# Cross-attention opening and softmax shift: GpSimd's low parts ahead of its comparisons, the shift by one matmul and eight row transfers a batch

### What is the reference?

```python
def _L0_xattn_ref(src, dst, mask, Wq, Wk, Wv, Wo, rel_bias):   # src 16x1601x256, dst 16x64x256, 16 heads of 16
    q = (dst @ Wq.T).reshape(B, T_q, H, D_K)
    k = (src @ Wk.T).reshape(B, T_k, H, D_K)
    v = (src @ Wv.T).reshape(B, T_k, H, D_K)
    scores = jnp.einsum('bqhd,bkhd->bhqk', q, k)
    scores = scores + rel_bias[:, rp_bucket][None]
    scores = jnp.where(mask, scores, -1000000000.0)
    attn = jax.nn.softmax(scores, axis=-1)
    out = jnp.einsum('bhqk,bkhd->bqhd', attn, v).reshape(B, T_q, H * D_K)
    return out @ Wo.T

x = x + _L0_xattn_ref(ctx_1024, _layernorm(x), mask, ...)
x = x + _L0_attn_ref(_layernorm(x), W_attn, W_proj)
x = x + _L0_ffn_ref(_layernorm(x), ...)
```

### What was edited?

Three parts. (1) S becomes one matmul that transposes the 8 columns of cm into 8 rows of a bank, one ScalarE copy of these 8x128 into a tile `shift`, and eight DMA transfers of one row (512 bytes) each on SyncE's queue into q2; the scores wait for the transfers. (2) In GpSimd's opening list the low part of chunk 3 comes ahead of near(0), the query's low part waits for the normalized rows, and the next batch's query comes ahead of near(1); the fourth query piece stands after four maxima of chunk 3. (3) VectorE's reciprocal writes into oN, and the tile oR is gone.

```diff
@@ -97,7 +97,7 @@
     q2 = sb("q2", [P, 2, HG, 4 * TQ], F32R)
     pT = sb("pT", [P, PTR, H * TQ], F32)
     oT = sb("oT", [P, DM], F32)
-    oR = sb("oR", [P, DM], F32)
+    shift = sb("shift", [PAIRS, P], F32R)
     oN = sb("oN", [P, HG, 2 * TQ], F32)
     s["identr"] = sb("identr", [P, P], F32R)
     s["head_rows"] = sb("head_rows", [P, 4], F32)
@@ -178,7 +178,7 @@
             if len(CHUNKS[c]) > 2:
                 yield (j, c, "V", 1), 1.0
             yield from (((j, c, "A", p), 0.8) for p in range(4, PAIRS))
-        yield from (((j, 0, "S", i), 0.6) for i in range(2))
+        yield (j, 0, "S", 0), 0.3
 
     def maxima(c):
         return [(0, c, "A", p) for p in range(PAIRS)]
@@ -196,8 +196,8 @@
     lead = ([K0, K1, TURN[0], V0, QUERY[0]] + NEARK + [K10, K11, ("mask", 0)]
             + mixed([V10, V11, NEARQ[0], K20, NEARQ[1], V20, NEARQ[2], K21, NEARQ[3]], maxima(1))
             + mixed([V21, K30, V30, K31, V31, TURN[1], TURN[2], QUERY[1]], maxima(2))
-            + mixed([QUERY[2], TURN[3], TURN[4], QUERY[3]], maxima(0)) + mixed([QUERY[4]], maxima(3)))
-    SHIFT = [(0, 0, "S", i) for i in range(2)]
+            + mixed([QUERY[2], TURN[3], TURN[4], QUERY[3]], maxima(0)) + maxima(3)[0:4] + QUERY[4:5] + maxima(3)[4:8])
+    SHIFT = [(0, 0, "S", 0)]
     ahead = [use for use in lead if len(use) == 2]
 
     FIRST, LAST = -LEAD, NKT * B + 5
@@ -223,7 +223,7 @@
 
         use = order[n]
         i = count[use]
-        return {"K": (k_lo, 2 * i + 2), "V": (v_out, i + 1), "A": (maxed, i + 1), "S": (shift_out, i + 1),
+        return {"K": (k_lo, 2 * i + 2), "V": (v_out, i + 1), "A": (maxed, i + 1), "S": (shift_staged, i + 1),
                 "D": (r_out, i + 1), "Y": (y_out, i + 1)}[use[2]]
 
     def bank(n):
@@ -390,9 +390,7 @@
             if j == 0:
                 pe.wait_ge(identr_ready, 1)
             pe.wait_ge(cm_ready, j + 1)
-            for z, p in enumerate((0, 1, 4, 5) if i == 0 else (2, 3, 6, 7)):
-                mm = pe.matmul(bank(n)[:, z * P:z * P + P], cm[:, p:p + 1].to_broadcast([P, P]), s["identr"][:, :],
-                               start=True, stop=True, skip_group_check=True)
+            mm = pe.matmul(bank(n)[0:PAIRS, 0:P], cm[:, :], s["identr"][:, :], start=True, stop=True, skip_group_check=True)
         elif kind == "D":
             if j == 0:
                 pe.wait_ge(ld_rest, 16 * 5)
@@ -412,7 +410,7 @@
             pe.wait_ge(k2_set, 4)
         if t == 0 and half == 0:
             pe.wait_ge(ql_ready, b + 1)
-            pe.wait_ge(shift_out, 2 * b + 2)
+            pe.wait_ge(shift_in, 128 * (b + 1))
         if t % 2 == 0 and half == 0:
             pe.wait_ge(k2_in[at], 32 * ((units - 1) // K2R + 1))
         u = 2 * g + half
@@ -470,11 +468,9 @@
                            bank(n)[0:kw, 0:len(ts) * DM].rearrange("p (t h e) -> p t h e", t=len(ts), e=DK),
                            ACT.Copy).then_inc(v_out, 1)
         elif kind == "S":
-            row = slice(64 - 64 * i, 65 - 64 * i)
-            if i == 0:
-                act.wait_ge(ql_ready, j + 1)
-            act.activation(q2[row, par, i:HG:2, :], bank(n)[row, :].rearrange("p (a f) -> p a f", a=2), ACT.Copy)\
-               .then_inc(shift_out, 1)
+            if j:
+                act.wait_ge(shift_in, 128 * j)
+            act.activation(shift[:, :], bank(n)[0:PAIRS, 0:P], ACT.Copy).then_inc(shift_staged, 1)
 
     def act_exp(act, g, half):
         b, t = batch_tile(g)
@@ -510,19 +506,19 @@
             v.wait_ge(work_full, n + 1)
             bias = near[:, i, :] if c == 0 else mneg[:, par, k0:k0 + w]
             v.tensor_tensor_reduce(bank(n)[:, 0:w], bank(n)[:, 0:w], bias, 1.0, -3e38, ALU.add, ALU.max,
-                                   mx[:, par, i, c:c + 1]).then_inc(maxed, 1)
+                                   mx[:, par, PAIR_ROW[i], c:c + 1]).then_inc(maxed, 1)
             if c == NC - 1 and i == PAIRS - 1:
                 v.wait_ge(maxed, 8 * NC * (j + 1))
-                at_least(v, shift_out, 2 * j)
+                at_least(v, shift_staged, j)
                 v.tensor_reduce(cm[:, :], mx[:, par, :, :], AX.X, ALU.max, negate=True).then_inc(cm_ready, 1)
         elif kind == "D":
             v.wait_ge(work_full, n + 1)
-            v.reciprocal(oR[:, :], bank(n)[:, 0:DM]).then_inc(r_out, 1)
-            v.wait_ge(r_out, j + 1)
+            rows = oN[:, :, par * TQ:par * TQ + TQ]
             if j >= 2 and j % 2 == 0:
                 v.wait_ge(work_full, place[(j - 1, 0, "Y", 0)] + 1)
-            v.tensor_tensor(oN[:, :, par * TQ:par * TQ + TQ], oT[:, :].rearrange("p (g q) -> p g q", g=HG),
-                            oR[:, :].rearrange("p (g q) -> p g q", g=HG), ALU.mult).then_inc(o_norm, 1)
+            v.reciprocal(rows, bank(n)[:, 0:DM].rearrange("p (g q) -> p g q", g=HG)).then_inc(r_out, 1)
+            v.wait_ge(r_out, j + 1)
+            v.tensor_tensor(rows, oT[:, :].rearrange("p (g q) -> p g q", g=HG), rows, ALU.mult).then_inc(o_norm, 1)
         elif kind == "Y":
             v.wait_ge(work_full, n + 1)
             v.tensor_tensor(x1[:, j // 2, :], bank(n)[:, 0:DM], x1[:, j // 2, :], ALU.add).then_inc(y_out, 1)
@@ -641,6 +637,18 @@
         for r in range(2):
             for i in range(2):
                 sp.dma_start(s["q_store"].ap()[64 * r:64 * r + 64, i:HG:2, cols], qD[64 * i:64 * i + 64, 0:2, cols]).then_inc(q_stored, 16)
+
+
+    PAIR_ROW = [4 * (p // 2 % 2) + 2 * (p // 4) + p % 2 for p in range(PAIRS)]
+
+    def sp_shift(sp, j):
+
+        sp.wait_ge(ql_ready, j + 1)
+        sp.wait_ge(shift_staged, j + 1)
+        for p in range(PAIRS):
+            row = slice(64, 65) if p // 2 % 2 == 0 else slice(0, 1)
+            sp.dma_start(q2[row, j % 2, p // 2, p % 2 * P:p % 2 * P + P].bitcast(F32),
+                         shift[PAIR_ROW[p]:PAIR_ROW[p] + 1, :].bitcast(F32)).then_inc(shift_in, 16)
 
     def cross_sp(sp, loads):
         x_rows = d["x"].rearrange("(n p) f -> p n f", p=P)
@@ -681,6 +689,9 @@
             for x in splits(g):
                 if x + 1 < B * NC:
                     sp_chunk(sp, x + 1)
+            for use in slots[g]:
+                if use[2] == "S":
+                    sp_shift(sp, use[0])
 
     def cross_pool(pool):
         pool.memset(qh[:, QR - 1, :, :].bitcast(F32), 0.0).then_inc(blank_set, 1)
@@ -696,8 +707,9 @@
         pool_mask(pool, 0)
         pool_query_hi(pool, 0)
         pool_split(pool, 2)
+        pool_split(pool, 3)
         pool_near(pool, 0)
-        pool_split(pool, 3)
+        pool.wait_ge(xn_ready, NT)
         pool_query_lo(pool, 0)
         pool.wait_ge(ql_ready, 1)
         for i in range(2):
@@ -705,8 +717,8 @@
             pool.wait_ge(k2_set, i + 3)
         pool_split(pool, 4)
         pool_mask(pool, 1)
+        pool_query_hi(pool, 1)
         pool_near(pool, 1)
-        pool_query_hi(pool, 1)
         pool.wait_ge(pro_full, len(ahead))
         pool.memset(V[1][:, :, :, DK:DK + 1], 1.0).then_inc(ones_set, 1)
         for g in range(FIRST, NKT * B):
```

More of the change, by code:

```diff
@@ L160, in cross_attention @@
     k_hi, k_lo, v_out, maxed = sem("k_hi"), sem("k_lo"), sem("v_out"), sem("maxed")
-    shift_out, r_out, y_out = sem("shift_out"), sem("r_out"), sem("y_out")
+    shift_staged, shift_in, r_out, y_out = sem("shift_staged"), sem("shift_in"), sem("r_out"), sem("y_out")
     mneg_ready, near_ready = sem("mneg_ready"), sem("near_ready")
```

### What does the profiler show before the change?

How to read it: one execution, slowest core, us unless ns; L and a number is a source line. 1 busy time by engine, 2 the same in 40 slices (tenths; PEclk the granted TensorE clock), 3 DMA queues, 4 the chain that set the end, 5 groups by cost and what they waited for, 6 DMA issues and landing times.

```text
span 1326.0 us, 35964 instructions
## 1 busy us (share of the span) xinstructions
PE 1280.7 (97%) x14430; PEld 1107.6 (84%) x14430; DVE 969.7 (73%) x2499; ACT 823.0 (62%) x1549; POOL 639.5 (48%) x507
## 2 busy tenths in 40 slices
PE   9699999999999999999999999979999999999997
PEld 8488988988988898898898887768788888888885
DVE  7766677677676667757767754779888888888888
ACT  6267767767767767777777676756544444444443
POOL 4553333442443434333344213643376777777764
PEclk9899999999999999999999999999999999999999
DMA  5243233223223323323322235100101101110000
GB/s 171 60 120 79 68 79 86 75 65 85 77 71 92 76 72 85 79 68 80 86 73 66 68 76 168 67 1 1 64 1 64 65 22 43 65 64 1 1 1 32
DMA packets 72101, 86.73 MB, mean 65 GB/s; under 512 B 19600, under 2 KB 59264, under 8 KB 70656
## 3 DMA queue, kind: packets, MB, share of 16 engines
q1 hardware_dynamic: 71568, 84.31, 23.4%
q10 hardware_dynamic: 368, 0.14, 0.0%
HBM read 55.04 MB, written 3.15 MB: 44 GB/s over the span
## 4 chain that ended last, share of the span: by engine, by line
PE 79%; DVE 9%; issue 5%; POOL 4%; ACT 3%; POOLq 0%; ACTq 0%; DVEq 0%
PE ps L1865 12%; PE ps L1832 11%; PE ps L372 11%; PE ps L381 8%; PE ps L438 8%; PE ps L387 7%; PE ps L423 7%; PE ps L424 6%; DVE kHL L503 3%; POOL f_acc L1691 1%; ACT kHL L463 1%; PE ps L394 1%; DVE ps L512 1%; PE ps L1844 1%; PE ps L404 1%
## 5 line engine op out<-in xcount | busy, mean ns | idle before, releaser
L491 ACT ACTIVATE pT<-ps,mcols 128x512 f32<-128x512 f32 (+1 forms) x416 | 309.1, 775 | 96.6 <-PE ps L424 55.9
L557 POOL TENSOR_TENSOR cL<-ctx,cH 128x1024 fp32r<-128x1024 f32 (+2 forms) x63 | 120.6, 1914 | 425.9 <-ACT cH L450 425.9
L503 DVE TENSOR_TENSOR kHL<-ps,kHL 64x512 fp32r<-64x512 f32 (+2 forms) x256 | 146.7, 573 | 176.2 <-ACT kHL L463 171.6
L512 DVE CUSTOM_DVE_ANT_0 ps<-ps,mneg 128x512 f32<-128x512 f32 (+1 forms) x384 | 231.7, 650 | 34.9 <-PE ps L387 32.4
L423 PE MATMUL ps<-qh,kHL 128*128 128x256 f32 (+1 forms) x832 | 220.1, 287 | 0.1
L424 PE MATMUL ps<-q,k 128*128 128x256 f32 (+1 forms) x832 | 215.4, 282 | 0.0
L387 PE MATMUL ps<-kHL,qh 128*128 128x512 f32 (+2 forms) x512 | 176.0, 375 | 9.2 <-issue 3.7
L1737 ACT ACTIVATE f_part<-ps,f_gate 128x256 f32<-128x256 f32 x256 | 107.4, 471 | 110.9 <-PE ps L1865 99.1
L1757 DVE SCALAR_TENSOR_TENSOR f_vh<-ps,f_gate,f_vh 128x128 f32<-128x128 f32 x448 | 157.3, 351 | 20.5
L1691 POOL TENSOR_TENSOR f_acc<-f_acc,f_part 128x512 f32<-128x512 f32 x128 | 165.5, 1293 | 13.8 <-ACT f_part L1737 13.7
L463 ACT ACTIVATE kHL<-ps 64x512 fp32r<-64x512 f32 (+2 forms) x256 | 127.5, 498 | 57.4 <-PE ps L372 52.9
(11 more groups left out here) (214 smaller groups left out, 2852.9 us busy)
## 6 DMA issues: line engine op xcount, KB each, us to landing
k<-kHL SPq DMA_DIRECT2D x192, 128.0 KB, 2.4
ctx<-in_ctxT SPq DMA_DIRECT2D x32, 512.0 KB, 4.5
vraw<-in_vw SPq DMA_DIRECT2D x8, 1024.0 KB, 5.2
oraw<-in_ow SPq DMA_DIRECT2D x8, 1024.0 KB, 7.8
ctx<-in_ctxT SPq DMA_DIRECT2D x16, 321.0 KB, 3.4
ctx<-in_ctxT SPq DMA_DIRECT2D x16, 256.0 KB, 3.7
m<-in_mask SPq DMA_DIRECT2D x16, 200.1 KB, 4.4
qkw<-in_qkT SPq DMA_DIRECT2D x1, 2048.0 KB, 7.7
```

The lines of the kernel that those rows point to most:

```text
L491: act.activation(pT[0:kw, g % PTR, c], psS[0:kw, u % 3, :], ACT.Exp, bias=s["mcols"][0:kw, 1, t, b:b + 1], scale=s["mcols"][0:kw, 0, t, b: ...
L503: v.tensor_tensor(kHL[par][other, 2 * i + g, k0:k0 + w], bank(n)[rows, 0:w], kHL[par][rows, 2 * i + g, k0:k0 + w].bitcast(F32), ALU.subtra ...
L512: v.tensor_tensor_reduce(bank(n)[:, 0:w], bank(n)[:, 0:w], bias, 1.0, -3e38, ALU.add, ALU.max, mx[:, par, i, c:c + 1]).then_inc(maxed, 1)
```

### What were the times without the change?

| | before |
|---|---|
| median of 3 runs | 1330.42 us (1326.41 to 1333.34) |
| profiled execution, its own time | 1327.74 us |
| its span | 1326.0 us |
| TensorE matmul busy | 1280.7 us, 97% |
| VectorE busy | 969.7 us, 73% |
| ScalarE busy | 823.0 us, 62% |
| GpSimd busy | 639.5 us, 48% |
| TensorE's share of the chain that ended last | 79% |
| matmul idle until GpSimd's cL (L557) | 5.4 us, once |
| matmul idle until VectorE's maxima (L512) | 3.5 + 0.7 us |

### Did it help?

The kernel now needs 6.0% more time.

The changed kernel takes 1408.85 us (median of 4 runs, 1408.1 to 1410.5) against 1330.62 us before (median of 4 runs); the ratio is 1.060, 95% interval 1.0568 to 1.0632. It is 78 us slower. The profiled execution took 1408.1 us, its span is 1406.3 us.

A forecast was written before the change was run, and what follows sets the result against it. TensorE was taken as the limit in the cross-attention's slots. From 1330.4 us, a net 3 us off for the opening and 3 us off for the slots gave about 1324.5 us, between 1314 and 1341.

The forecast's parts named there:

- The opening gains about 4.5 us of TensorE's wait for GpSimd: Opening: chunk 3's low part can be ready before near(0) starts, removing about 4.5 us of TensorE's wait; net -3 us.
- The 1.5 us that I gave back: Opening: the first shift's detour over eight transfers, with the query stores queued behind it on SyncE, costs 1.5 us.
- One matmul for eight saves 0.77 us a batch: Cross-attention slots: one 0.11 us matmul replaces eight shift matmuls, saving 0.77 us a batch, 11.5 us over 15 batches.
- The key copies stand behind the rows and TensorE waits 0.55 us a batch: Slots, SyncE's queue: next batch's keys land at +7.7, TensorE comes at +7.15; some 0.55 us a batch, 8 us in all.
- the strongest way to the slower side: Slots: rows at 0.65 us each, keys at +8.9, TensorE waits 1.75 us a batch; about 1342 us; slower by over 0.5%: 0.25.
- ScalarE's shorter copy and VectorE's reciprocal in place lie off the path: Slots: these two edits were claimed to lie off the path; no size was given.

The follow-up runs named there:

- the old places: The changed kernel with the shift's share in the placing of uses put back from 0.3 to 1.2, eight transfers kept: 1384.08 us, ratio 1.0421.

### Why was the prediction wrong?

Forecast was 1324.5 us, a small gain; measured were 1408.85 us, 78 us slower. **The main cause is the place of the shift's eight row transfers in SyncE's in-order program, ahead of the copies of the next batch's first keys.** TensorE's first score matmul of a batch waited 48.1 us in sum, 3.2 us in the mean of 15 batches, for keys whose copies could not be issued before the rows. With the same eight transfers put behind the key copies, and nothing else changed, the kernel took 1356.8 us, and with four transfers in place of eight, still ahead of the key copies, 1353.1 us. A second cause is that the shift's smaller share in the list that places TensorE's work moved other work to other places: with that share alone put back the changed kernel took 1384.1 us, with the share put back and four transfers 1322.0 us, with the share put back and the eight transfers behind the key copies 1327.2 us. Even the best of these is no better than the new opening with the old shift, 1321.2 us.

Point by point:

- *The opening gains about 4.5 us of TensorE's wait for GpSimd.* Right in mechanism, small in size: waits of 5.4 and 0.8 us for GpSimd went. With the opening's edits alone on the old kernel the time fell by 6.8 us (ratio 0.9948, 0.9936 to 0.9961). The 1.5 us that I gave back because the first shift now goes through eight transfers were 2.5: its matmul came 6.4 us sooner than before the change, the first scores only 3.9 us, since TensorE stood 5.3 us for the transfers.
- *One matmul for eight saves 0.77 us a batch.* Right, as busy time. With four transfers and the old places TensorE's matmuls were busy 12.7 us less than with the opening alone, which is 0.79 us for each of 16 batches.
- *The key copies stand behind the rows and TensorE waits 0.55 us a batch.* The mechanism was right and this term was mis-sized six times: 3.2 us. A row took the queue 0.62 to 0.76 us where 0.5 was taken from a load at a quiet place of the program, and the keys' copies were issued 1.0 to 2.1 us later than forecast. In the batch at 272 us they were issued 5.7 us behind the shift's matmul, not 4.65, and landed at 8.8, not 7.7; TensorE was ready after 6.65, not 7.15, and 0.25 us passed from the landing to its start. That is a wait of 2.4 us where 0.55 was forecast, and the other batches have 2.4 to 3.6. The last has 6.0: without work for a next batch TensorE was ready after 3.4.
- *What I had as the strongest way to the slower side* took a row at 0.65 us and gave 1342 us. It had about the right price of a row and still missed 67 us, mainly because two steps were not in the sum at all.
- *First missing step: the clock.* In the batch at 272 us TensorE idled 2.4 us; more than 1 us after the idle time its granted clock fell to the lower of its two levels and was 0.57 over 4 us, which is about 1.7 us more. Seven more batches lost the same, six about twice as much, and one, with a wait of 2.44 us, nothing. In the slots the clock was 0.95 in the mean, before 1.00. The matmuls were busy 16.9 us longer although the single matmul had saved some 12.7, so the lower clock cost about 30 us, an estimate from these two numbers. With four transfers, and with the keys first, it was 0.99 in the mean. Going from eight transfers to four took 30.5 us of idle time off TensorE's matmuls and 21.5 us of busy time as well. The Trainium skill, page "TensorE: Matmul & The Clock Gate", section "HAM oscillation — how this bites in real kernels", tells of a matmul loop that waits for DMA in each round and starts the next one at the lower clock; by that section the price of a wait is more than its length. The trace agrees in 14 of 15 batches, though in eight of them the first matmuls behind the wait still ran at the higher clock.
- *Second missing step: the places.* The diff also changes the shift's share in the list that places the uses, from 1.2 in two pieces to 0.3. I read that line as bookkeeping. It moves other uses of a batch to other places, and four effects can be seen. The last maximum came behind the 64 value matmuls (1.0 us) and straight ahead of the shift, whose matmul then waited 0.96 us for VectorE, 14.5 us in sum. TensorE came to the first scores half a microsecond sooner after the shift, which is that much more of a wait for keys (with the share put back it needed 7.2 us again). A matmul of the maxima came too close behind the projection of its keys and started 0.1 us after VectorE had finished their low part: 6.7 us of idle time in sum, 13.8 us once four transfers let TensorE come in time, and at most 5.5 us with the share put back as well. And VectorE's multiply of the output with its reciprocal fell together with GpSimd's low parts, and took 2.04 us where it had taken 0.75; no wait of TensorE shows that this cost time (0.6 us, once, before and after). With the share put back the first went, the others shrank or went, and the time fell by 24.8 us; it fell by 29.6 us where the keys went first (1356.8 to 1327.2), and by 31.1 us with four transfers (1353.1 to 1322.0).
- *ScalarE's shorter copy and VectorE's reciprocal in place lie off the path.* For ScalarE nothing speaks against it: it was busy 805.6 us of the span, 823.0 before, and no wait of TensorE for it grew by more than 0.3 us. For VectorE the writing in place did no harm: with the share put back its reciprocal took 1.75 us and its multiply about 0.75 us, as before the change. The multiply's time went up by the change's placing, not by its edit.

The sum from the traces: 63.4 us more of matmul idle time (48.1 for keys, 14.5 for cm, the rest the first shift and smaller waits less what the opening won) and 16.9 us more of matmul busy time (the lower clock, less 12.7 saved) make the 80.3 us by which the span grew. How the gain of the old places divides into its effects stays open: they were only put back together.

### What carries over to other kernels?

A transfer that waits for fresh data blocks all that stands behind it in its engine's program: before putting it there, look which copy of the next stage comes next in that queue and when it was issued until now, and put it behind, or merge its pieces, since the queue here was paid by the transfer and not by the byte. A wait of TensorE of a few microseconds at every stage can cost its length and then again as lower clock: here 1.7 us or more behind 14 of 15 waits of 2.4 to 6.0 us. A weight in a placing list is a change of the whole schedule: when a piece is merged or made cheaper, put the new order of the instructions beside the old before costing anything.

### What did the runs show of the hardware?

The price of one transfer on SyncE's queue was nearly the same for 512 bytes (0.62 to 0.76 us a row, in the mean of eight), for two rows of 512 bytes (0.62 to 0.71, in the mean of four) and for a key copy of 128 KB (0.67, as 1.33 for the two behind the rows in the batch at 272 us).

VectorE's multiply with both inputs in SBUF took 0.42 us at its shortest, about 0.75 us in 14 of 16 batches of the kernel before and about 2.04 us in 14 of the changed kernel, and what GpSimd did meanwhile fits the difference. The timelines of both engines in the changed kernel, and then in the kernel before:

```profile
292.40 2.04 DVE L521 TENSOR_TENSOR oN<-oT,oN 128x256 f32<-128x256 f32 x1
...
291.77 2.38 POOL L553 TENSOR_TENSOR cL<-ctx,cH 128x1024 fp32r<-128x1024 f32 x1 [12.62 <-ACT cH L448]
```

```profile
272.20 0.76 DVE L524 TENSOR_TENSOR oN<-oT,oR 128x256 f32<-128x256 f32 x1
...
270.26 2.42 POOL L595 TENSOR_TENSOR q<-qb,qh 128x1024 fp32r<-128x1024 f32 x1
```

In both kernels the multiply ended 0.28 to 0.29 us after GpSimd's instruction did (294.44 and 294.15; 272.96 and 272.68), however early it had begun. The same holds, with 0.27 to 0.30 us, in 14 batches of each kernel. In the two batches that are left GpSimd ran a MEMSET beside the multiply or nothing, and it took 0.42 to 0.43 us. The Trainium skill, page "SBUF — State Buffer", section "SBUF: two separate sides", says that a VectorE operation with two SBUF inputs and a GpSimd operation that reads SBUF exclude each other from a shared pair of ports for a whole instruction, and the one that comes later waits; both traces agree.
